# The next batch's value projections moved from short to long steps of attention, and its query and key flips one step apart

### Which function is being tuned?

```python
def attention(x, kv_d_w, q_d_w, k_u_w, v_u_w, q_u_w, rope_k_w, rope_q_w, o_w):
    kv_d = x @ kv_d_w                                  # 512 -> 128
    q_d = x @ q_d_w
    k_p = (kv_d @ k_u_w).reshape(b, s, NH, RD)         # NH = 16, RD = 16
    q_p = (q_d @ q_u_w).reshape(b, s, NH, RD)
    v = (kv_d @ v_u_w).reshape(b, s, NH, HD)           # 128 -> 512, HD = 32
    k_r = apply_rope((x @ rope_k_w).reshape(b, s, NH, RD), cos, sin)
    q_r = apply_rope((q_d @ rope_q_w).reshape(b, s, NH, RD), cos, sin)
    k = jnp.concatenate([k_p, k_r], axis=-1)
    q = jnp.concatenate([q_p, q_r], axis=-1)
    scores = jnp.einsum('bqhd,bkhd->bhqk', q, k) * scale
    scores = jnp.where(causal[None, None], scores, jnp.finfo(scores.dtype).min)
    probs = jax.nn.softmax(scores, axis=-1)
    return jnp.einsum('bhqk,bkhd->bqhd', probs, v).reshape(b, s, H) @ o_w
```

### Which lines change?

In steps 0 to 15 the value projections of the next batch (steps 6, 8, 14, 15) are gone, with their evictions; they stand after the long steps 26, 27, 28 and 29, all in bank 3 instead of banks 2 and 5. The flips of the next batch's query tiles 2 and 3 move from steps 22 and 26 to 22 and 24, those of its key tiles from 24 and 28 to 23 and 25. VectorE takes the rests of them in the middle of a long step, after its first head, and no longer after its second. The instructions themselves are the same.

```diff
-        BANK = {"zt": (2, 5, 2, 5), "kvd": 2, "qd": 5, "v": (2, 5, 5, 5), "pp": (5, 2, 3, 3), "hnt": (3, 5, 2, 5),
+        BANK = {"zt": (2, 5, 2, 5), "kvd": 2, "qd": 5, "v": (3, 3, 3, 3), "pp": (5, 2, 3, 3), "hnt": (3, 5, 2, 5),
                 "tq": (5, 5, 3, 3), "tk": (2, 2, 3, 3)}
...
@@ ScalarE, between @@
-                    if s in (6, 8):
-                        v_out(then, s // 2 - 3)
...
-                if then < BATCH:
-                    if s in (14, 15):
-                        v_out(then, s - 12)
...
-                    if s in (22, 26):
-                        queries_out(then, s // 4 - 3)
-                    if s in (24, 28):
-                        keys_out(then, s // 4 - 4)
+                    if s in (22, 24):
+                        queries_out(then, s // 2 - 9)
+                    if s in (23, 25):
+                        keys_out(then, s // 2 - 9)
+                    if s in (26, 27, 28, 29):
+                        v_out(then, s - 26)
...
@@ VectorE @@
-                    if s in (23, 27):
-                        queries_rest(then, s // 4 - 3)
-                    if s in (25, 29):
-                        keys_rest(then, s // 4 - 4)
...
+            def halfway(b, s):
+
+                then = b + 1
+                if then < BATCH:
+                    if s in (23, 25):
+                        queries_rest(then, s // 2 - 9)
+                    if s in (24, 26):
+                        keys_rest(then, s // 2 - 10)
...
-                if 1 <= at <= len(UNITS) and UNITS[at - 1][1] != 0:
-                    n = UNITS[at - 1][0]
-                    between(n // NS, n % NS)
+                if 1 <= at <= len(UNITS):
+                    n, e = UNITS[at - 1]
+                    if e == 0:
+                        halfway(n // NS, n % NS)
+                    else:
+                        between(n // NS, n % NS)
...
@@ TensorE, between @@
                     if s in (6, 8):
                         turned(then, s // 2 - 3)
-                        values(then, s // 2 - 3)
...
-                if then < BATCH:
-                    if s in (14, 15):
-                        values(then, s - 12)
...
-                    if s in (22, 26):
-                        queries_flip(then, s // 4 - 3)
-                    if s in (24, 28):
-                        keys_flip(then, s // 4 - 4)
+                    if s in (22, 24):
+                        queries_flip(then, s // 2 - 9)
+                    if s in (23, 25):
+                        keys_flip(then, s // 2 - 9)
+                    if s in (26, 27, 28, 29):
+                        values(then, s - 26)
```

### Where does the old version spend its time?

One profiled execution on the slowest core, in us unless ns is written; L12 is line 12 of the kernel. 1 busy time (PEld: TensorE's weight loads), 2 busy tenths in 40 slices (PEclk: granted clock), 3 DMA queues, 4 the chain that ended last, 5 costly groups with the idle time before them and its releaser, 6 DMA issues. The chain is left out here.

```text
span 1947.4 us, 33637 instructions
## 1 busy us (share of the span) xinstructions
PE 1578.6 (81%) x8846; PEld 1207.7 (62%) x8847; DVE 1346.9 (69%) x2659; ACT 1017.5 (52%) x1941; POOL 889.6 (46%) x654
## 2 busy tenths in 40 slices
PE   4478898898884799999466530899999999999991
PEld 3445666566553577777355430688788788778881
DVE  6736867677662667676474330799999999989992
ACT  1124635455340566665111100688888888878880
POOL 4100010201123124544125576478888888778881
PEclk9588999999996899999655555899999999999996
DMA  9135344253504337754611023487888778898768
GB/s 324 56 77 131 88 113 114 66 152 83 136 2 146 122 105 167 163 106 83 205 64 39 28 69 88 117 214 151 205 171 180 178 176 207 199 224 182 128 125 285
DMA packets 170843, 266.20 MB, mean 137 GB/s; under 512 B 21856, under 2 KB 97504, under 8 KB 169024
## 3 DMA queue, kind: packets, MB, share of 16 engines
q0 software_dynamic: 52624, 113.84, 29.0%
q1 hardware_dynamic: 118128, 151.24, 26.4%
HBM read 150.55 MB, written 87.33 MB: 122 GB/s over the span
## 5 line engine op out<-in xcount | busy, mean ns | idle before, releaser
L1573 DVE TENSOR_TENSOR moe_w_lo<-moe_w_up,moe_w_hi 128x1536 fp32r<-128x1536 f32 (+1 forms) x216 | 408.7, 1892 | 22.7 <-ACT moe_w_hi L1459 22.7
L1459 ACT ACTIVATE moe_w_hi<-moe_w_up 128x1536 fp32r (+3 forms) x216 | 343.2, 1589 | 21.2 <-SPq L1361 21.2
L1400 POOL DMA_INDIRECT moe_rows<-moe_rows,moe_ids x200 | 314.4, 1572 | 68.1 <-issue 58.2
L1668 PE MATMUL psum<-moe_w_hi,moe_rows_hi 128*128 128x384 f32 (+1 forms) x864 | 322.9, 374 | 18.4 <-DVE moe_rows_lo L1567 18.4
L1669 PE MATMUL psum<-moe_w_lo,moe_rows_hi 128*128 128x384 f32 (+1 forms) x864 | 304.0, 352 | 0.0
L1670 PE MATMUL psum<-moe_w_hi,moe_rows_lo 128*128 128x384 f32 (+1 forms) x864 | 303.7, 352 | 0.0
L1694 PE MATMUL psum<-moe_w_down,moe_hid_t 128*128 (+1 forms) x544 | 268.8, 593 | 1.8 <-DVE moe_tail_t L1561 1.2
L1416 POOL DMA_INDIRECT moe_sum<-moe_res,moe_ids x100 | 165.5, 1655 | 101.6 <-ACT moe_res L1496 53.0
L1416 POOL DMA_INDIRECT moe_other<-moe_res,moe_ids x100 | 168.0, 1680 | 90.7 <-ACT moe_res L1496 46.2
L1567 DVE TENSOR_TENSOR moe_rows_lo<-psum,moe_rows_hi 128x512 fp32r<-128x512 f32 x216 | 148.9, 689 | 54.6 <-issue 43.2
L1668 PEld LDWEIGHTS psum<-moe_w_hi,moe_rows_hi 128*128 128x128 f32 x864 | 164.1, 190 | 26.3 <-DVE moe_rows_lo L1567 18.8
(11 more groups left out here) (270 smaller groups left out, 2928.6 us busy)
## 6 DMA issues: line engine op xcount, KB each, us to landing
moe_w_up<-in_L_ffn_w_gate SPq DMA_DIRECT2D x32, 384.0 KB
moe_w_up<-in_L_ffn_w_up SPq DMA_DIRECT2D x32, 384.0 KB
q_st<-q_hi SPq DMA_DIRECT2D x64, 128.0 KB, 2.8
k_st<-k_hi SPq DMA_DIRECT2D x64, 128.0 KB, 2.9
k_st<-k_lo SPq DMA_DIRECT2D x64, 128.0 KB, 3.2
q_st<-q_lo SPq DMA_DIRECT2D x64, 128.0 KB, 3.1
moe_w_down<-in_L_ffn_w_down SPq DMA_DIRECT2D x32, 256.0 KB
moe_w_down<-in_L_ffn_w_down SPq DMA_DIRECT2D x64, 128.0 KB
```

What stands on the lines that cost most here:

```text
L1400: pool.indirect_dma_start(rows[u][:, :], None, d["rows"], bass.IndirectOffsetOnAxis(ids[:, t:t + 1], 0)).then_inc(gathered[u], 16)
L1459: sc.activation(w_hi[u % SPLITS][:, :], w_up[:, bass.ds(at * DC, DC), :].rearrange("p a n -> p (a n)"), ACT.Copy).then_inc(T["wh"], 1)
L1573: v.tensor_tensor(w_lo[u % SPLITS][:, :], w_up[:, bass.ds(at * DC, DC), :].rearrange("p a n -> p (a n)"), w_hi[u % SPLITS][:, :].bitcast(F ...
L1668: mm(ps[:, 2 + i, 0:2 * I], hi, w_h, start=(k == 0), stop=False)
```

### How fast was the old version?

| | |
|---|---|
| median of three runs | 1947.14 us (1941.29 to 1947.68) |
| the profiled execution | 1949.34 us, span 1947.4 us, mean granted clock of TensorE 0.878 |
| PE, TensorE matmul | 1578.6 us busy, 81% |
| DVE, VectorE | 1346.9 us, 69% |
| ACT, ScalarE | 1017.5 us, 52% |
| POOL, GpSimd | 889.6 us, 46% |

### Did it help?

The kernel now needs 1.1% more time.

The changed kernel takes 1968.07 us (median of 6 runs, 1960.10 to 1971.50), the kernel before 1947.33 us (median of 6). The ratio is 1.0109, with a 95% interval of 1.0086 to 1.0132: 20.7 us more, 17 to 26 by the interval. The profiled execution took 1966.8 us, with a span of 1964.9 us.

The account below looks back on a forecast made before the run. TensorE was taken to set attention's pace: 10 to 12 us gained in the short steps, less 7 to 8 us lost in the long ones, nets 3 to 4 us of 1947. Predicted 1943.5 us, 8 in 10 between 1935 and 1952.

Parts of the forecast that it names:

- TensorE sets the pace in the short steps, so four values less give back 3.4 to 4 us a batch: Short steps of attention: removing four value projections saves about 3.4 us a batch, perhaps 4 in batch 1; 10 to 12 us over three.
- The price of a value: Short steps: each value projection holds TensorE for about 0.86 us, from its two matmuls and the slower scores behind them.
- the lower clock of batch 1: Short steps of batch 1: four projections removed save perhaps 4 us of TensorE time there instead of about 3.4 us.
- The long steps: Attention's steps with flips: they hide very little, so the moved work costs some 2.5 us a batch, 7 to 8 in three.
- waits that they would fill: Long steps: in each of two pairs that lose their flip, two values let 0.3 to 0.5 us of waits be filled.
- The strongest way to the other side: Long steps: ScalarE's added evictions and waits for bank 3 cost 1.5 us in each of twelve pairs; 1955 us; slower 0.17.

### Why was the prediction wrong?

The forecast was 1943.5 us, a gain of 3 to 4 us, within 1935 to 1952. Measured were 1968.07 us, 20.7 us more than before (ratio 1.0109, interval 1.0086 to 1.0132).

**The cause in short.** In the traces the long steps, which took over the value projections, cost 11.6 us more, the prologue ahead of attention 8.6 us more, and the short steps, which lost the projections, with the steps behind them up to 18, gave back only 2.6 us: +17.6 us. The forecast had +7 to 8, nothing, and -10 to -12 us. So one step of it failed, one term was left out altogether, and a third was too small.

**The term that was left out: a wait in the prologue, 8.6 us, about half of the loss.** The forecast counted attention's steps and nothing ahead of them. The table of banks is shared. Putting the values in bank 3 also moved those of batch 0, which stand ahead of attention between two uses of bank 3 by the rotation. There TensorE waited 2.33 us for VectorE four times, 9.3 us in all, and the prologue grew from 49.8 to 58.4 us. With the old banks put back in the prologue alone, the changed kernel took 1953.8 us against 1943.8 us before, a ratio of 1.0052 (interval 1.0031 to 1.0072) in place of 1.0109. With bank 3 in the prologue alone, the kernel before rose to 1956.4 us (ratio 1.0088, interval 1.0057 to 1.0118), its first exponent 11 us late and every later stretch measured as long as before; its granted clock was lower than the changed kernel's in parts of that stretch. The Trainium skill, Perfetto Trace Analysis, section Optimization Strategy, says that one gap repeating on the engine that ought to be saturated can mean that there is not enough SBUF or PSUM for the next tile; by that reading the four equal waits of 2.33 us are the sign of a bank too few, and the trace agrees.

**The step that failed in the sum: "TensorE sets the pace in the short steps, so four values less give back 3.4 to 4 us a batch".** They gave back 1.1, 0.0 and 1.5 us in the trace. TensorE's 10.00 busy us of 10.00 stood beside VectorE's 9.59, and the first was taken for the bound; the ends of matmuls in a profile are modelled, so a full TensorE is no proof. From the rotation after step 6 to step 12 VectorE works with hardly a gap (13.4 of 14.2 us), and from step 4 to step 12 batch 2 took 28.4 us with the values and without them. Leaving the later batches' values out of the kernel before altogether changed nothing that shows (1942.9 us against 1943.8, ratio 0.9999, interval 0.9979 to 1.0019), and 2.4 us more VectorE work a batch made the stretch 2.4 us longer, 28.4 to 30.8 us. The price of a value was not the mistake. The rows quoted for its 0.86 us add up to only 0.46 + 0.32 = 0.78 us, but from the rotated part's first matmul to the end of the scores behind it the traces have 2.81 us with a value between and 1.95 us without, which is 0.86 us.

**What lay behind steps 14 and 15 depended on the clock.** From step 14 to step 18 the gain of 1.5 us in batch 2 is what two values cost (14.7 to 13.2 us, both at a granted clock of 1.00). In batch 1 the same two values less gained 0.05 us: the clock fell to 0.50, the lower level of 1.2 GHz, after TensorE had stood idle for 1.34 us, and stayed there while TensorE was busy for 12.00 of 12.00 us. The average over the stretch was 0.62 after and 0.81 before. The forecast had counted the lower clock of batch 1 as a larger gain.

**The long steps: right in direction, too small by a third.** Forecast were +2.5 us a batch, measured +4.0, +4.0 and +3.6. That TensorE has no slack there was right: two steps went from 4.90 to 6.04 us in batch 2, and from 5.03 to 6.04 us in the others, with two values in place of one flip. Four values are 3.4 us of TensorE work, and the forecast took some 0.9 us off that for waits that they would fill. In batch 2 nothing was filled on balance: the wait on the exponent was 0.31 us where it had been 0.35 us, and the batch lost 3.6 us. In batches 0 and 1 a term was missing. The flips one step apart share bank 3, and the key flips waited there 1.12 and 0.66 us for VectorE to take the rest of the queries, while VectorE also had the norm for the batch after next; in batch 2, without the norm, they waited 0.30 us. With the flips moved and the values left in the short steps the long steps cost 1.74, 1.77 and 0.42 us more in the three batches, and the kernel took 1946.8 us against 1943.8 (ratio 1.0018).

**The strongest way to the other side had the right direction.** It named the single bank 3, with values and flips waiting on one another in the long steps. The flips did, for 1.8 us a batch in batches 0 and 1; the bunched values did not, and with the values set between the flips instead, most of them waited 0.40 us. Its 1955 us stayed 13 us short: it took 10 us of gain from the short steps and did not have the prologue.

**The sum as it was.** Prologue +8.6, long steps +11.6, short steps and the first long ones -2.6 us: +17.6 us against 17 to 26 us measured. For the changed kernel with the prologue's banks put back, the same sum gives +8.7 us, and +10.0 us was measured (6 to 14 by the interval).

Open: with bank 3 in the prologue alone and with more VectorE work, the totals moved by more than their traces' stretches, 13.2 against 11.4 us and 14.7 against 6.4 us. The part behind attention, from the start of the last step on, which no kernel changes, took 1381 to 1389 us in the eight traces, so one trace of each can't tell where.

### What carries over to other kernels?

Ask of every table that a change edits who else reads it: here the loop's new bank reached a prologue that runs the same helper in another order. Where two engines are both near full, take work from one or add work to it in a run of its own, and see whether the stretch moves; a TensorE at 10 of 10 us gave nothing back, and the VectorE at 9.6 set the time. Moving work pays by the difference between the two places, and in a place where the pace is set by another engine the work was free already.

### What did the runs show of the hardware?

A wait of 1.3 us on TensorE was followed by half clock in some stretches and not in others. Rows of the changed kernel around the wait at 306.6 us in batch 1, and behind them:

```profile
304.15:306.60 2.45, 2.45 (x29) 1.96 (x28) 0.49 (x2) 1.03 (x5) 0.00 (x0) 1.00 0.85 278
306.60:308.00 1.40, 0.06 (x2) 0.07 (x2) 1.29 (x3) 0.00 (x0) 0.00 (x0) 0.80 0.84 323
308.00:320.00 12.00, 12.00 (x68) 9.89 (x69) 5.95 (x13) 3.52 (x11) 0.00 (x0) 0.50 0.73 176
322.00:324.00 2.00, 1.80 (x14) 1.26 (x12) 1.85 (x4) 1.18 (x4) 0.00 (x0) 1.00 0.00 0
```

TensorE worked for 12 us on end at 1.2 GHz before 2.4 GHz came back. The same wait (1.26 us) in batch 2 of the kernel before passed at 1.00 throughout. In steps 14 to 18 this is worth more than the 1.5 us of the two values there: without them the stretch took 13.2 us at full clock and 17.4 to 18.0 us otherwise, and with them 14.7 us at full clock and up to 21.1 us in the kernel with the flips alone (granted 0.68). The Trainium skill, TensorE: Matmul & The Clock Gate, section What's actually happening, says that the throttled state is the default and that activity lifts it. Here the clock came back while TensorE was busy throughout, so the trace agrees with the direction of that rule, and the row of 12 us shows how dear the way back can be.
